# Issuing the residual row loads of a delta-rule attention and quantised FFN kernel at a different event

## The diff under test

For groups 0 to 5 SyncE waits, before it issues the load of the residual rows of group g, for the first of `begin_inverse`'s two events of group g+2, which runs in the same round, instead of the second gating of group g. Groups 6 and 7 keep their own waits. The load itself, its buffer and the order of the queue stay the same.

```diff
                 else:
                     sp.wait_ge(out_made.sem, out_made.after(back(g, 2), NT))
                     if g == groups - 2:
                         sp.wait_ge(u_full.sem, u_full.after(groups - 1, 2))
                     else:
-                        sp.wait_ge(gated.sem, gated.after(g, NT))
+                        sp.wait_ge(inv_begun.sem, inv_begun.after(g + 2, 1))
                 sp.wait_ge(res_loaded.sem, res_loaded.after(back(g, 1), 16))
                 sp.dma_start(x1_rows[g], x_g[g]).then_inc(res_loaded.sem, 16)
```

## The program it belongs to

```python
# attention (delta rule), H = 16 heads of d = 32, x: (8, 2048, 512)
q, k, v = silu(causal_conv1d(x @ W, w, b))      # q and k l2-normed per head, q / sqrt(d)
gate, beta = x @ Wg, sigmoid(x @ Wb)
def step(S, qkvb):
    err = (v_t - einsum('bhk,bhkv->bhv', k_t, S)) * b_t
    S = S + einsum('bhk,bhv->bhkv', k_t, err)
    return S, einsum('bhk,bhkv->bhv', q_t, S)
o = rms_norm(scan(step)) * nw * silu(gate);  attn = o @ Wo
# ffn: rows and weight in blocks of 32 on the FP6 E2M3 grid, one scale a block
ffn = dequant(quant(x)) @ dequant(quant(weight)).T + bias

x = x + layernorm(attn(layernorm(x)))           # this x is the residual of the change
x = x + layernorm(ffn(layernorm(x)))
```

## Where the time went without the edit

| | |
|---|---|
| time, median of 3 | 625.89 us (624.2 to 625.9) |
| the profiled execution | 624.95 us; span of its slowest core (core 2) 623.1 us, of the others 618.3 to 622.3 us |
| mean granted TensorE clock, dies 0 and 1 | 0.970, 0.974 |
| busy: PE, DVE, ACT, POOL | 544.4 us (87%), 508.8 us (82%), 320.7 us (51%), 285.8 us (46%) |
| shares of the chain that ended last | PE 53%, DVE 19%, issue 12%, ACT 9%, POOL 4%, DMA 1% |
| residual rows, load of 512 KB | 8 issues, 4.0 us to landing (median of the 7 into late_rows) |
| x rows, load of 512 KB | 8 issues, 3.7 us to landing |
| output rows, store of 256 KB | 16 issues, 2.1 to 2.6 us to landing |
| DMA packets' time, q1 (data) and q8 (instructions) | 9.4% and 1.3% of the 16 engines' span |
| residual loads not shown below that the change touches, issued at | 170.38, 441.07 and 507.90 us; longest "issue" gap of PE begun within 5 us around each: 0.77, 0.75 and 0.27 us |

### Profiler output for the unedited kernel

One profiled execution on the slowest core, in us unless ns is written; L12 is line 12 of the kernel. 1 busy time (PEld: TensorE's weight loads), 2 busy tenths in 40 slices (PEclk: granted clock), 3 DMA queues, 4 the chain that ended last, 5 costly groups with the idle time before them and its releaser, 6 DMA issues.

```text
span 623.1 us, 32619 instructions; the slowest of 8 cores (618.3 to 623.1 us)
## 1 busy us (share of the span) xinstructions
PE 544.4 (87%) x14354; PEld 377.7 (61%) x14354; DVE 508.8 (82%) x1247; ACT 320.7 (51%) x922; POOL 285.8 (46%) x411
## 2 busy tenths in 40 slices
PE   1998999778798988999899989998899989879995
PEld 0883677556656764577656765587557765544431
DVE  1399789998998889887989899879989799965552
ACT  2858538544745484436743484337643673323331
POOL 4016021719872457436472456345662644274241
PEclk9998999989997998999999998999999999979997
DMA  5800100200011001100110001110100010011001
GB/s 173 271 3 1 35 2 6 72 3 4 3 38 37 5 5 36 37 24 18 38 37 20 21 7 35 37 37 5 37 3 21 21 38 4 20 55 37 20 36 50
DMA packets 10323, 21.04 MB, mean 34 GB/s; under 512 B 963, under 2 KB 963, under 8 KB 10182
## 3 DMA queue, kind: packets, MB, share of 16 engines
q1 hardware_dynamic: 10182, 18.95, 9.4%
HBM read 14.75 MB, written 4.19 MB: 30 GB/s over the span
## 4 chain that ended last, share of the span: by engine, by line
PE 53%; DVE 19%; issue 12%; ACT 9%; POOL 4%; DMA 1%; POOLq 0%; SPq 0%; ACTq 0%; DVEq 0%
PE bank L664 6%; PE o_ps L615 6%; PE bank L548 6%; DVE acc L1132 6%; PE bank L549 5%; PE bank L550 5%; PE bank L684 5%; PE bank L539 5%; PE bank L605 4%; DVE outer L1219 4%; DVE inv L1223 4%; ACT grid_q L931 3%; PE state_ps L615 2%; PE chain_ps L615 2%; ACT acc L819 2%
## 5 line engine op out<-in xcount | busy, mean ns | idle before, releaser
L1132 DVE SCALAR_TENSOR_TENSOR acc<-bank,taps,acc 128x253 f32<-128x253 f32 (+2 forms) x252 | 104.0, 469 | 0.0
L1223 DVE TENSOR_TENSOR inv<-inv,outer 128x30 f32<-128x30 f32 (+14 forms) x240 | 86.8, 362 | 8.0
L1219 DVE TENSOR_TENSOR outer<-inv 128x30 f32<-128x30 f32 (+14 forms) x240 | 87.3, 364 | 6.8
L854 ACT ACTIVATE u_sb<-o_ps 128x128 f32<-128x128 f32 x64 | 17.9, 280 | 104.4 <-PE o_ps L615 104.3
L664 PE MATMUL bank<-w_o,o_gated 128*128 128x512 f32 x128 | 67.1, 642 | 1.5 <-issue 1.4
L684 PE MATMUL bank<-w_f,late_rows 128*128 128x512 f32 x128 | 64.8, 631 | 0.0
L1574 POOL TENSOR_TENSOR o_rstd<-o_var,minus_half 128x16 f32<-128x16 f32 x16 | 46.5, 2918 | 20.2 <-DVE o_var L1245 20.2
L1560 POOL TENSOR_TENSOR neg_b_gram<-neg_b_gram,mask_rows 128x256 f32<-128x256 f32 x32 | 22.7, 727 | 59.9 <-DVE neg_b_gram L1180 59.9
L1546 POOL TENSOR_TENSOR kv_tok<-v_tok,k_norm 128x1024 f32<-128x1024 f32 x8 | 15.3, 1912 | 73.5 <-issue 73.5
L931 ACT ACTIVATE grid_q<-z_q,inv_scale 128x32 fp8e4<-128x32 f32 x224 | 48.9, 311 | 0.0
L605 PE MATMUL bank<-kq 32*32 32x64 f32 x2048 | 37.6, 217 | 11.8 <-issue 11.1
(11 more groups left out here) (248 smaller groups left out, 1496.7 us busy)
## 6 DMA issues: line engine op xcount, KB each, us to landing
x_in<-in_x_dram SPq DMA_DIRECT2D x8, 512.0 KB, 3.7
late_rows<-in_x_dram SPq DMA_DIRECT2D x7, 512.0 KB, 4.0
out_dram<-late_rows SPq DMA_DIRECT2D x12, 256.0 KB, 2.2
late_rows<-in_L_attn_Wk_dram SPq DMA_DIRECT2D x4, 256.0 KB, 5.8
late_rows<-in_L_attn_Wq_dram SPq DMA_DIRECT2D x4, 256.0 KB, 8.2
late_rows<-in_L_attn_Wv_dram SPq DMA_DIRECT2D x4, 256.0 KB, 8.7
late_rows<-in_L_attn_Wg_dram SPq DMA_DIRECT2D x4, 256.0 KB, 9.4
z_q<-in_L_ffn_weight_dram SPq DMA_DIRECT2D x2, 512.0 KB, 6.9
```

Source lines behind the costliest of these rows:

```text
L1132: dve.scalar_tensor_tensor(a[:, m, lag:], b[:, m, 0:G - lag], taps_of(g)[:, t, 2 * half + m, j:j + 1], a[:, m, lag:], ALU.mult, ALU.add).t ...
L1219: dve.tensor_tensor(o, inv[:, j + 1:, j:j + 1].broadcast_to([P, n, j]), inv[:, j:j + 1, 0:j].broadcast_to([P, n, j]), ALU.mult).then_inc(s ...
L1223: dve.tensor_tensor(inv[:, j + 1:, 0:j], inv[:, j + 1:, 0:j], o, ALU.add).then_inc(s.sem, 1)
```

## Measured

The kernel needs nearly the same time, 0.41% less.

The changed kernel takes 623.99 us, the kernel before 626.59 us (medians of 21 runs each, taken together). The ratio is 0.9959, with a 95% interval of 0.9945 to 0.9973: faster by 0.41%, or 2.6 us. The forecast was 622.7 us, with a range of 619.5 to 626.0.

What follows compares the result with a forecast made beforehand. TensorE and VectorE take turns on the chain, TensorE holding it from mid-round with issue gaps beside loads. Three gaps less 3 x 0.75 us gave 4.2 us, taken as 3.2: 622.7 us, range 619.5 to 626.0.

Steps and rivals of the forecast that it cites:

- The idle stretches called issue are TensorE short of instructions during a load: TensorE's gaps at 239.2, 306.7 and 372.2 us, within or touching residual loads, read as instructions lacking while 512 KB occupy the DMA engines.
- All three long gaps, 2.38, 1.69 and 2.34 us, fall to about 0.75 us: 4.2 us: TensorE's gaps at 239.2, 306.7 and 372.2 us each keep about 0.75 us without a load beside them, saving 4.2 us.
- the term 2.38 - 0.75: Share of the 4.2 us sum from TensorE's gap at 239.2 us: 2.38 us, of which about 0.75 us stays.
- the sum: Savings on TensorE's three issue gaps: 2.38 + 1.69 + 2.34 - 3 x 0.75 = 4.2 us, of which 3.2 us was taken.
- 3.2 us forecast: Gain taken from the 4.2 us, some given up where VectorE sets the next round or another core ends last.
- The load costs nothing at its new place, with 7.5 us of slack: Load moved to 314.4 us lands at about 318.4, rows first wanted at 325.9: 7.5 us left, nothing new waits.
- few instructions beside long products: At 314.4 us TensorE is in long 128x512 products, said to need far fewer instructions per microsecond.
- The gaps reappear wherever the load goes: 32x32 bursts at 314.4 us still need fetches; time stays about 625.5 us, or 627; within 0.3% given 0.31.

## Afterwards

### Why the prediction was right, and where its steps were not

**The main cause.** The kernel is 2.6 us faster (ratio 0.9959, 0.9945 to 0.9973) because 512 KB no longer move on the DMA engines while TensorE issues a dense run of small products and needs its next 16 KB of instructions. With the load moved but a second load of the same size put back at the old moment, the gating, the kernel took 1.0026 of the time before (1.0006 to 1.0047). With a DRAM-to-DRAM copy there it took 1.0038, and with a load of only 64 bytes there 0.9956. Bytes in flight at that moment cost; SyncE's issue, its wait and writes into SBUF don't. With the six loads left out altogether it took 0.9962, so one load at the new moment costs next to nothing. The one place where the cost was seen in all traces is a stop of TensorE near 240 us, in the round in which group 3 (counted from 0) passes its first stage. With only the load of that round moved, the mean span of the eight cores fell from 622.2 to 620.8 us.

**"The idle stretches called issue are TensorE short of instructions during a load."** Right for the one near 240 us. At the same instruction the stop lasted 1.52 us on the mean core before, 0.73 after, and 1.52 to 2.09 in the three kernels with 512 KB there against 0.71 to 0.77 in the five without. The instruction packet ahead of it came 5.6 us after the one before it on the slowest core of before, starting as the load ended, and 3.6 us after it on the slowest core of the changed kernel. On all 16 core traces with a load into SBUF at that moment the packet started between 0.07 us ahead of the load's end and 0.33 us behind it. Which part of the path held the packet up was not measured. The Trainium skill's page "DMA: Bandwidth & Descriptors", section "Queues, rings and completion order", says that a DMA engine takes turns between its queues a packet at a time. The traces, where the instruction packet moved only as the load ended, neither show nor rule out such turns, as they don't tell when the packet was asked for.

**"All three long gaps, 2.38, 1.69 and 2.34 us, fall to about 0.75 us: 4.2 us."** This step failed for two of the three. The one near 306 us is 1.96 us long after the change and was 2.23 us on a core of a kernel that leaves these loads out altogether; the one near 372 us still reached 2.13 us after the change and 2.41 us without any load. In the mean of the eight cores the first of these two is 1.79 us before, 1.82 after and 2.07 without the loads, and the second 1.24, 1.40 and 1.31. They are stops that TensorE makes there in any case. That each gap lay beside a load was a coincidence in time, and the rows of before had a hint of it: the gap at 372.19 us began 0.4 us before its load was issued at 372.62. A wait and a transfer side by side don't show that one causes the other. Only the term 2.38 - 0.75 = 1.6 us held: it came to 1.5 us from one slowest core to the other (2.38 - 0.86), and to 0.8 us in the mean of the cores (1.52 - 0.73). And the 0.75 in it was not measured without a load: it was the longest gap beside three other loads of the same size. That it came out as the 0.73 of the changed kernel is luck; what those rows did say is that a load need not bring a long gap.

**What the sum left out.** A gap of that length can cost TensorE's clock as well. Before, three of eight cores (1, 2 and 5) ran at 1.2 GHz for 3.4 us right behind it, and on core 2 four 128x512 products took 3.36 us in place of 1.98, another 1.4 us. In the 40 core traces without 512 KB there, no core fell there. Gap and clock together put 70.4 to 70.6 us between the start of this round's inverse and that of the next on those three cores, against 67.3 to 69.1 on all cores after; the means are 69.5 and 68.1. As the metric is the slowest core, cores with the fall may weigh more than others; two of the three were the two slowest in that execution. How much of the 2.6 us that makes was not measured. On the slowest core the 1.4 us of the clock, which the sum had at nothing, stood in for most of the 2.5 us of the two terms that fell away. So 3.2 us forecast and 2.6 us measured are close by luck, through two errors of opposite sign.

**"The load costs nothing at its new place, with 7.5 us of slack."** Right as far as the times show. With the loads of groups 0 to 5 left out the kernel took 0.9962 of the time before, as with the change (0.9959). The load lands at 316.5 us and its rows are first wanted at 324.04, 7.5 us later. The reason given, few instructions beside long products, is too broad: with a second 512 KB there the ratio was 1.0001, with stops of up to 2.07 us, and the low clock on three cores, in the round of group 7, the last to enter. The changed kernel has a little of it: in the 12 us behind the transpose that begins that inverse, gaps of 0.45 us a core in the mean, and 3.4 us at the low clock on two cores, where the kernel before and the one without the loads have no gap.

**"The gaps reappear wherever the load goes" (the way to no gain).** It did not come true for one load of 512 KB. Doubling the load shows that it was not far off.

**What stays open.** The round near 240 us accounts for 1.4 us on the mean core and up to some 2.4 us on a core that had the fall of the clock (70.5 against 68.1). With that load alone moved, the time of the slowest core was 0.9985 of before (0.9964 to 1.0007), an interval that includes 1 and ends just above 0.9959. The mean span of the eight cores fell by 1.4 us (0.8 to 2.2), against 2.0 us (1.4 to 2.5) with all six loads moved and 64 bytes at the old moment. What is left for the other five loads is 0.5 us, too little to tell from nothing here. The gaps of the later rounds vary from run to run by more than that, and no place for it was found. A second load in the same round costs at the new moment as well; the 1.0026 and 1.0001 of the two places don't differ clearly.

### What to carry to other kernels

A bulk load that nobody waits for can still cost, when it runs while an engine issues many small instructions: look for "issue" gaps on the chain and at the instruction queue's packets beside them, and put the load where instructions are long, one at a time. Before adding such gaps up, ask at which instruction each stands and whether it is as long on other cores and in rounds where the load is elsewhere; those that are belong to the instruction stream and don't go away. Look also at what the next long products take: a gap that also costs the clock counts twice, and with the slowest core as the metric, a fall on a few of eight cores may be enough.

### What the runs showed of the hardware that was not expected

- TensorE stopped between the same two instructions in 64 of 64 core traces, and went on 1.2 to 1.6 us after an instruction packet of 16 KB had landed, whatever the length of the stop.
- While 512 KB of a load into SBUF were in flight, the next of these packets started only as the load ended (16 of 16 core traces).
- 512 KB in flight lengthened the time between two such packets from 3.5 to 4.1 us to mostly 4.1 to 5.6 us, also when they went from DRAM to DRAM; 64 bytes did not.
- Stops of 1.69 to 2.24 us stand near 305 us on every core of the changed kernel and of the one without the loads, with no data transfer beside them. In the kernel before, with a load beside them, they were 1.69 to 1.96 us.
- Behind stops of 1.57, 1.83 and 2.38 us on three cores of the kernel before, the granted clock was at 1.2 GHz for 3.4 us. Behind those of 0.46 to 1.13 us at the same place it stayed at 2.4 GHz, and so it did behind a stop of 1.57 us on a fourth core of the kernel before and on three cores with stops of 2.2 us beside the DRAM copy: the length of the stop alone doesn't decide it.
